# Edge parts of 28, 28, 27 and 21 steps with four blocks in the last, and TensorE's batch order of ranks, messages, sums

### Which function is being tuned?

```python
x = x + _L0_gnn_ref(_layernorm(x), W, bias, src, dst, edge_weight)
x = x + _L0_ffn_ref(_layernorm(x)[None], ...)[0]

def _L0_gnn_ref(x, W, bias, edge_row, edge_col, edge_val):
    h = x @ W
    msgs = h[edge_col] * edge_val[:, None]
    return jax.ops.segment_sum(msgs, edge_row, num_segments=N_NODES) + bias
```

### What does the change do?

The parts get 28, 28, 27 and 21 steps. Each tile has four blocks and one extra block in the last part, and five and one in the others; which tiles have the extra block is set by part (28, 28, 28 and 22 tiles). The last part's steps each sum five tiles of the part before instead of four. Rows below 448 of a tile, instead of below 416, are not cleared, and one clear of 28 extra blocks is dropped. In TensorE's queue, a batch's ranks (of the next batch) come ahead of its messages. In the diff `closes(k, j)` replaces `j == 25` also where the other engines test for the end of a part.

```diff
-FLOOR = 416
+FLOOR = 448
+STEPS = (28, 28, 27, 21)
+FIRST_STEP = (0, 28, 56, 83, 104)
+CHUNKS = (5, 5, 5, 4)
+EXTRA_FIRST = (0, 25, 51, 76)
+EXTRA_COUNT = (28, 28, 28, 22)
...
+def closes(k, j):
+
+    return j == STEPS[k] - 1
...
+        def fast_items(s0, j, bt):
+
+            def number(m):
+                return s0 + m + min(m // 5, EXTRAS) if m >= 0 else s0 - 1
+
+            def extra_number(e):
+                return s0 + 6 * e + 5 if e >= 0 else s0 - 1
+
+            slots = ((0,), (1, 2), (3,), (4,))
+            todo = []
+            for m in (5 * (j - 1) + r for r in slots[bt]):
+                if m < NT:
+                    todo.append(("main", m // 4, m % 4, number(m), number(m - 2) + 1, number(m - 4) + 1))
+            if bt == 3 and j <= EXTRAS:
+                todo.append(("extra", j - 1, 4, extra_number(j - 1), extra_number(j - 2) + 1, extra_number(j - 2) + 1))
+            return todo
...
                 for bt in range(GROUPS_A_STEP):
+                    if not (k == PARTS - 1 and closes(k, j) and bt == 3):
+                        ranks(q if bt < 3 else q + 1, (bt + 1) % 4)
                     message(q, bt)
-                    if not (k == PARTS - 1 and j == 25 and bt == 3):
-                        ranks(q if bt < 3 else q + 1, (bt + 1) % 4)
                     for item in items_back(k, j, q, bt, 1):
                         aggregate(*item)
...
-                if k == 1 and j == EXTRAS + 1:
-                    clear_space(act, kit, 1, kit.extra0[3], EXTRA, MAIN * P, P)
...
-                    for m in range(MAIN if n < NT else 2):
+                    for m in range(LAST_CHUNKS if n < NT else 2):
                         last = t_.matmul(agg_ps[i % RING][:, 0 if n < NT else m, :], lhsT=hot[:, i % RING, m, :], rhs=data[:, m, 0:D],
-                                         start=(m == 0 or n >= NT), stop=(m == MAIN - 1 or n >= NT))
+                                         start=(m == 0 or n >= NT), stop=(m == LAST_CHUNKS - 1 or n >= NT))
...
                 def make_hot(i):
                     n = order[i]
-                    m = MAIN if n < NT else 2
+                    m = LAST_CHUNKS if n < NT else 2
```

More of the change, by code:

```diff
@@ L125, in build_constants @@
     for k in range(PARTS):
-        last = g.memset(kit.limit[:, k, kit.extra0[k]:kit.extra0[k] + EXTRA], float(STRIDE))
+        if CHUNKS[k] < MAIN:
+            g.memset(kit.limit[:, k, 0:EXTRA_FIRST[k]], float(CHUNKS[k] * P))
+        last = g.memset(kit.limit[:, k, EXTRA_FIRST[k]:EXTRA_FIRST[k] + EXTRA_COUNT[k]], float((CHUNKS[k] + 1) * P))
     g.memset(kit.limit[:, PARTS, :], float(FLOOR))
@@ L151, in build @@
     assert Q <= P and OVER < RUN_EDGES and TAIL == 2 and GROUPS == 24 and SG % 2 == 0 and STAIL == 1
-    assert Q == PARTS * 26 and NT == 98
+    assert Q == FIRST_STEP[PARTS] and NT == 98 and EXTRA_FIRST[-1] + EXTRA_COUNT[-1] == NT
     kit = Kit()
@@ L160, in build @@
     kit.KEPT, kit.SLOTS, kit.SG = KEPT, SLOTS, SG
-    kit.PQ = Q // PARTS
     kit.ROWLEN = D + 1
-    kit.extra0 = [round(k * (NT - EXTRA) / (PARTS - 1)) for k in range(PARTS)]
+    kit.extra0 = EXTRA_FIRST
     kit.xn_dram = nc.dram_tensor("xn_rows", [NT * P, D], F32, kind="Internal").ap()
@@ L167, in build @@
     kit.rel_dram = nc.dram_tensor("rel_rows", [Q, STEP_RUNS, RUN_EDGES], BF16, kind="Internal").ap()
-    SPACE = NT * STRIDE + kit.PQ * STEP_RUNS * RUN_EDGES
+    SPACE = NT * STRIDE + max(STEPS) * STEP_RUNS * RUN_EDGES
     kit.space = [nc.dram_tensor(f"space{i}", [SPACE, kit.ROWLEN], F32, kind="Internal").ap() for i in range(2)]
@@ L488, in _ @@
             for k in range(1, PARTS):
-                last = vec.tensor_scalar(past[:, k - 1:k], col[:], float(k * kit.PQ), float(P), ALU.is_ge, ALU.mult)
+                last = vec.tensor_scalar(past[:, k - 1:k], col[:], float(FIRST_STEP[k]), float(P), ALU.is_ge, ALU.mult)
             st.wait(last)
@@ L544, in spread @@
     space, base, ROWLEN = kit.space, kit.base, kit.ROWLEN
-    N, D, Q, PQ, NT = kit.N, kit.D, kit.Q, kit.PQ, kit.NT
+    N, D, Q, NT = kit.N, kit.D, kit.Q, kit.NT
     GROUPS_A_STEP, RUN_GROUPS = kit.BATCHES, CH // BATCH
@@ L568, in spread @@
         extra_rows = sb(c, "extra_rows", [P, 2 * ROWLEN])
-        bad = hot[0:1, :, :, :].rearrange("o b m e -> o (b m e)")[:, 0:(2 * PARTS + 2) * NT].rearrange("o (a h) -> o a h", h=NT)
+        bad = hot[0:1, :, :, :].rearrange("o b m e -> o (b m e)")[:, 0:(PARTS + 4) * NT].rearrange("o (a h) -> o a h", h=NT)
         rank_bank = [ps(f"rank_ps{i}", [P, 2 * D]) for i in range(2)]
@@ L607, in steps @@
             for k in range(PARTS):
-                q0 = k * PQ
+                q0 = FIRST_STEP[k]
                 body(k, 0, q0)
@@ L623, in steps @@
                         body(0, j, j)
+                    for j in range(25, STEPS[0]):
+                        body(0, j, j)
+                elif k == PARTS - 1:
+                    for j in range(1, STEPS[k]):
+                        body(k, j, q0 + j)
                 else:
@@ L630, in steps @@
                         body(k, EXTRAS + 2, q)
-                body(k, 25, q0 + 25)
+                    for j in range(25, STEPS[k]):
+                        body(k, j, q0 + j)
         def items(k, j, q, bt):
@@ L637, in items @@
                 return []
-            i = q - k * PQ - 1
+            if k == PARTS - 1:
+                return fast_items(s0, j, bt)
+            i = q - FIRST_STEP[k] - 1
             if j <= EXTRAS:
@@ L642, in items @@
                 return [main, ("extra", i, 4, s + 1, s - 3, s - 3)] if bt == 3 else [main]
-            if j < 25 or bt < 2:
+            if j < 25 or j == 25 and bt < 2:
                 s = s0 + 5 * EXTRAS + 4 * (i - EXTRAS) + bt
@@ L647, in items @@
             return []
+        def fast_items(s0, j, bt):
[11 more added lines that the diff above has]
+            return todo
         def items_back(k, j, q, bt, back):
+            if k == PARTS - 1:
+                n = 4 * j + bt - back
+                return items(k, n // 4, q, n % 4) if n >= 4 else []
             if bt >= back:
                 return items(k, j, q, bt - back)
-            before = {1: 0, 2: 1, EXTRAS + 1: EXTRAS, EXTRAS + 2: EXTRAS + 1, 25: EXTRAS + 2}.get(j, 0)
+            before = {1: 0, 2: 1, EXTRAS + 1: EXTRAS, EXTRAS + 2: EXTRAS + 1, 25: EXTRAS + 2, 26: 25, 27: 26}.get(j, 0)
             return items(k, before, q - 1, bt - back + 4) if j > 0 else []
@@ L682, in load_run @@
                     for b in range(2):
-                        sp.wait_ge(kit.h_stored[b], 16 * (q - 1))
+                        sp.wait_ge(kit.h_stored[b], 16 * (min(q - 1, 25 - b) if isinstance(q, int) else q - 1))
                     hold(kit, sp)
-                if isinstance(q, int) and q == PQ and g == 0:
+                if isinstance(q, int) and q == FIRST_STEP[1] and g == 0:
                     sp.wait_ge(kit.h_stored[0], 16 * (NODES - NODES // 2))
@@ L711, in body @@
                     for b in range(GROUPS_A_STEP):
-                        sp.wait_ge(scattered[b], 16 * BATCH * k * PQ)
+                        sp.wait_ge(scattered[b], 16 * BATCH * FIRST_STEP[k])
                 for bt in range(GROUPS_A_STEP):
@@ L715, in body @@
                         load_rows(k, *item)
-                    if not (j == 25 and k == PARTS - 1):
+                    if not (closes(k, j) and k == PARTS - 1):
                         if bt % 2 == 1:
-                            load_run(k if j < 25 else k + 1, q + 1, bt // 2)
+                            load_run(k + 1 if closes(k, j) else k, q + 1, bt // 2)
                         else:
@@ L828, in group @@
             def group(k, j, q, bt):
-                last = k == PARTS - 1 and j == 25
+                last = k == PARTS - 1 and closes(k, j)
                 if not (last and bt >= 2):
@@ L879, in _ @@
             st.rebase(extra)
-            vec.memset(bad[:, 0:PARTS, NT - 1:NT], 0.0)
-            vec.tensor_scalar(bad[:, 0:PARTS, 0:NT - 1], counts[:, 0:PARTS, 0:NT - 1], float(FLOOR), None, ALU.is_lt)
-            st.wait(vec.tensor_tensor(bad[:, PARTS:, :], counts[:], kit.limit[:], ALU.is_gt))
+            vec.memset(bad[:, 0:2, NT - 1:NT], 0.0)
+            vec.tensor_scalar(bad[:, 0:2, 0:NT - 1], counts[:, 0:2, 0:NT - 1], float(FLOOR), None, ALU.is_lt)
+            st.wait(vec.tensor_tensor(bad[:, 2:, :], counts[:], kit.limit[:], ALU.is_gt))
             st.wait(vec.tensor_reduce(worst[:], bad.rearrange("o a h -> o (a h)"), op=ALU.max, axis=AX.X))
@@ L987, in body @@
                 for bt in range(GROUPS_A_STEP):
-                    if not (k == PARTS - 1 and j == 25 and bt == 3):
-                        part = (k if j == 25 else PARTS + (j == 15) if k == 0 and j in (9, 15) else None) if bt == 2 else None
+                    if not (k == PARTS - 1 and closes(k, j) and bt == 3):
+                        part = (k if closes(k, j) else PARTS + (j == 15) if k == 0 and j in (9, 15) else None) if bt == 2 else None
```

(23 more changed lines are left out.)

### What did one profiled run look like?

How to read it: one execution, slowest core, us unless ns; L and a number is a source line. 1 busy time by engine, 2 the same in 40 slices (tenths; PEclk the granted TensorE clock), 3 DMA queues, 4 the chain that set the end, 5 groups by cost and what they waited for, 6 DMA issues and landing times. The chain is left out here.

```text
span 2859.5 us, 52031 instructions
## 1 busy us (share of the span) xinstructions
PE 2272.0 (79%) x12659; PEld 1831.5 (64%) x12659; DVE 1930.6 (68%) x4335; ACT 1193.1 (42%) x3509; POOL 1889.0 (66%) x1856
## 2 busy tenths in 40 slices
PE   3776677677988788789888868888884999449997
PEld 2555555456867676667676656767663788339996
DVE  3666666656776676677776666767663899866664
ACT  2666666643444344444444444444442122122221
POOL 0777677776777677777777777777776255452443
PEclk8999899979999999999999999999997999659999
DMA  8899998999988997889898979899984999711232
GB/s 240 256 276 280 279 270 250 262 255 291 312 275 292 286 283 232 269 281 291 279 285 265 278 219 295 279 289 281 277 268 151 332 354 355 274 46 30 45 47 37
DMA packets 313487, 705.24 MB, mean 247 GB/s; under 512 B 45435, under 2 KB 158732, under 8 KB 313082
## 3 DMA queue, kind: packets, MB, share of 16 engines
q1 hardware_dynamic: 172682, 400.23, 47.7%
q0 software_dynamic: 89264, 231.89, 24.8%
q10 hardware_dynamic: 51445, 72.02, 8.7%
HBM read 378.97 MB, written 325.00 MB: 246 GB/s over the span
## 5 line engine op out<-in xcount | busy, mean ns | idle before, releaser
L1055 POOL DMA_INDIRECT space<-msg,put_row x1664 | 1602.2, 963 | 589.6 <-issue 419.0
L925 PE MATMUL agg_ps<-held_rows,hot 128*128 128x256 f32 x2940 | 713.1, 389 | 61.5 <-DVE base L782 61.4
L914 PE MATMUL msg_ps<-window_high,pick 128*128 128x256 f32 x1664 | 505.4, 332 | 196.2 <-ACT msg L982 98.5
L982 ACT ACTIVATE msg<-msg_ps,cur 128x256 f32<-128x256 f32 x1664 | 648.3, 476 | 0.0
L925 PEld LDWEIGHTS agg_ps<-held_rows,hot 128*128 128x128 f32 x2940 | 539.8, 192 | 140.4 <-DVE base L782 59.5
L914 PEld LDWEIGHTS msg_ps<-window_high,pick 128*128 128x128 f32 x1664 | 329.3, 198 | 293.7 <-ACT msg L982 210.5
L958 ACT ACTIVATE before_sum<-rank_ps,share_bias,share_scale 128x98 bf16<-128x98 f32 x412 | 178.3, 433 | 738.7 <-PE rank_ps L900 729.9
L915 PE MATMUL msg_ps<-window_low,pick 128*128 128x256 f32 x1664 | 436.6, 291 | 0.0
L825 DVE SCALAR_TENSOR_TENSOR put_row<-edges,rank 128x4 int32<-128x4 f32 x416 | 67.4, 162 | 463.2 <-DMA space<-msg,put_row 448.2
L915 PEld LDWEIGHTS msg_ps<-window_low,pick 128*128 128x128 f32 x1664 | 332.1, 200 | 5.3
L817 DVE TENSOR_TENSOR found<-rank_ps,home 128x392 f32<-128x392 f32 x416 | 233.3, 561 | 141.6 <-ACT before_sum L958 141.4
(11 more groups left out here) (211 smaller groups left out, 2800.3 us busy)
## 6 DMA issues: line engine op xcount, KB each, us to landing
held_rows<-space SPq DMA_DIRECT2D x360, 642.5 KB, 6.3
rel<-rel_rows SPq DMA_DIRECT2D x208, 256.0 KB
window<-h_rows SPq DMA_DIRECT2D x208, 128.0 KB
space<-msg,put_row POOLq DMA_INDIRECT x1664
space<-zero ACTq DMA_DIRECT2D x14, 1799.0 KB
more_rows<-space SPq DMA_DIRECT2D x32, 642.5 KB, 6.3
space<-zero ACTq DMA_DIRECT2D x11, 1574.1 KB, 11.4
out<-base SPq DMA_DIRECT2D x1, 12416.0 KB
```

The lines of the kernel that those rows point to most:

```text
L914: t_.matmul(msg_ps[half][:, i, :], lhsT=pick[:, g, e0:e0 + P], rhs=high[:, g, :], start=True, stop=False)
L925: last = t_.matmul(agg_ps[ring % 2][:, 0, :], lhsT=hot[:, ring % 2, m, :], rhs=data[:, m, 0:D], start=(m == 0), stop=(m == MAIN - 1))
L982: last = act.activation(msg[:, bt, kk, 0:D], msg_ps[half][:, i, :], ACT.Copy, scale=cur[:, g, WGT, k0 + kk:k0 + kk + 1])
L1055: pool.indirect_dma_start(out=space[k % 2], out_offset=bass.IndirectOffsetOnAxis(ap=put_row[:, bt, kk:kk + 1], axis=0), in_=msg[:, bt, kk, ...
```

### How long did it take before?

| what | value |
|---|---|
| time, median of 3 runs | 2869.19 us (2868.78 to 2871.39) |
| profiled execution, its own time | 2861.24 us |
| span of its profile | 2859.5 us |
| PE busy in the span | 2272.0 us |
| DVE busy | 1930.6 us |
| POOL busy | 1889.0 us |
| ACT busy | 1193.1 us |
| bytes moved by DMA | 705.24 MB, mean 247 GB/s |

### Did it help?

The edit cost 2.4% of the run time.

The changed kernel takes 2936.86 us (median of four runs, 2933.49 to 2942.79) against 2868.99 us for the kernel before beside it: a ratio of 1.0238, 95% interval 1.0218 to 1.0258, which is 68 us slower. The profiled execution spans 2932.6 us, 73.1 us more than before. The experiments have the kernel before beside them at 2854.5 us (2855.3 us beside the last of them, which ran on another chip than the rest), so their times are compared as ratios.

The account below looks back on a forecast made before the run. GpSimd was taken to bound the scatter stage, and VectorE, in place of TensorE, the closing stage. Gains of 8, 26 and 3 us less a 3 us charge gave 34 us, so 2835 us, range 2814 to 2852.

Parts of the forecast that it names:

- GpSimd sets the pace of the scatter stage: While parts are scattered, GpSimd issues 79 scatters in quiet hundreds of microseconds, whatever TensorE does.
- TensorE's order in a batch lies off that path: In the scatter stage, messages that are ready sooner only wait longer for GpSimd; no gain was claimed.
- The last part costs 3 us: Last part of 21 steps, five tiles a step: about 525 matmuls in 100 us needed, 3 us charged.
- The strongest way to end slower: Dense last part 10% below GpSimd's pace for 420 us, closing tiles gain nothing: about 2903 us; slower overall given 0.03.
- Fewer clears give 8 us ahead of the last part: Scatter stage, where GpSimd fell below its pace: fewer clears take some 10 MB away, a gain of 8 us.
- A closing tile falls from 2.22 to about 1.95 us: Closing stage: VectorE becomes the limit, a tile gains 0.27 us, 98 tiles gain 26 us.
- Three pairs fewer give 3 us: Closing stage, wholly on the path: three pairs of extra blocks fewer give about 3 us.
- The terms behind the scatter stage: Closing stage: 26 us from 98 faster tiles and about 3 us from three pairs of extra blocks fewer.

### Why was the prediction wrong?

The prediction was 2835 us, range 2814 to 2852, and the kernel came out at 2936.86 us, 2.4% slower than before instead of 1.2% faster. The main cause of the outcome: in the last part, whose steps sum five tiles instead of four, one batch holds two tiles, and over buffers two deep TensorE and VectorE then wait for each other once per step. GpSimd, left without messages, fell from 79 scatters in 100 us to 59, and the scatter stage ended 110.7 us later. With VectorE's additions moved to the start of a batch in that part, and nothing else altered, GpSimd was back at 79 to 80 and the time at 0.9884 of the kernel before.

Point by point:

- *GpSimd sets the pace of the scatter stage, and TensorE's order in a batch lies off that path.* Right in the kernel before: with the new order alone the ratio was 0.9995. But it holds only while nobody else is slower; in the last part the pace passed to the TensorE and VectorE circle. There the changed kernel with the old order came out at 1.0335 of the kernel before, with the new one at 1.0238.
- *The last part costs 3 us, because it needs about 525 matmuls in 100 us and an earlier stretch held 542.* This is the step that failed: in place of 3 us the last part cost some 117 us (an estimate: the scatter stage ended 110.7 us later, although the changed kernel had been five scatters, 6 us, ahead at 1800 us). The load was judged about rightly: with the additions moved the last part ran 540 matmuls and 314 to 319 GB/s at GpSimd's full pace. What failed is the inference from throughput. The stretch with 542 matmuls had them one tile to a batch, with every buffer coming free a batch ahead of its next use. The change's slots put the second and third tile of a step in one batch. TensorE's accumulators are two deep, so the third tile's sum needs, within a single batch, the addition of the first. That addition stood in VectorE's queue behind the fourth tile's one-hot matrix and three instructions for the edges (`found`, `pick` and a reduction). And that matrix, its buffers being two deep as well, needed TensorE's sum of the second tile. In a step of the trace TensorE stood still for 3.49 us there, VectorE for 2.68 us ahead of that and for 3.23 us behind it, and GpSimd for 5.68 us: the next messages stood behind the third tile's sum in TensorE's queue, while the row numbers had been ready for 7.5 us. The diff and the code around it show all of this beforehand: the waits in `fast_items` name the tile two before, `slots` has a pair, and VectorE adds between `found` and `put_row`.
- *The strongest way to end slower was put as a dense last part 10% below GpSimd's pace, about 2903 us.* The place was right. The reason (density, at 317 GB/s) was wrong, as the last part moved 236 to 255 GB/s from 1800 to 2200 us; the size was too small, as 59 instead of 79 is 25%; and the closing tiles gained all the same.
- *Fewer clears give 8 us ahead of the last part.* By 1800 us the changed kernel had issued 1353 scatters, the one before 1348; five scatters at 1.27 us (100 us over 79) are 6 us. The size is near, but the cause is not shown: the kernel before with the new order alone, which has every clear, had issued 1355 by then, and the changed kernel with the additions moved, the same up to the last part, 1358.
- *A closing tile falls from 2.22 to about 1.95 us, because VectorE takes over as the limit.* From the first to the last of the 98 additions it was 214.4 us before and 191.5 us after, 2.21 and 1.97 us per tile over 97 steps. VectorE's compare went from 801 to 670 ns (665 estimated), and VectorE was busy 98.75 of 100 us. Right; 23 us instead of 26.
- *Three pairs fewer give 3 us.* The stage from the counts' comparison to the first addition went from 55.3 us (2183.1 to 2238.4) to 41.4 us (2293.8 to 2335.2), 14 us. Mis-sized, but much of it is borrowed: before, GpSimd still issued scatters some 18 us past that comparison; after, having been starved, it was done about 8 us past it. In the run with VectorE's additions moved first, GpSimd was behind again and this stretch took 51.4 us (2171.8 to 2223.2), which is 4 us less than the 55.3 us before.

With the failed step repaired by that move of the additions, 0.9884 of 2868.99 us would be 2836 us, where 2835 was predicted. The terms behind the scatter stage carry that: 23 and 4 us, where 26 and 3 were forecast. That it comes within 1 us is partly luck, as the 8 us ahead of the last part are not shown.

That an addition whose sum was done a batch earlier (at 1999.2 us, the addition starting at 2006.13 us) had to wait with the matrix ahead of it is VectorE's queue taking its instructions in order, as these rows show it. The Trainium skill, "TensorE: Matmul & The Clock Gate", in the table at its head, has VectorE as a strict queue, first in, first out. The trace agrees: the fourth tile's matrix waited 2.68 us for TensorE, and nothing behind it ran in that time.

### What carries over to other kernels?

When work is packed more densely, compare not only the load of each engine with a stretch that held as much, but write down, for the fullest slot, which buffer each instruction takes over and where in the other engine's queue the release stands. Here two-deep buffers with one tile to a batch left TensorE waits of at most 1.0 us for the addition; two tiles in one batch turned two relaxed waits into a circle, and no engine's busy share showed it. The first remedy cost nothing here and gave the whole loss back: put the instruction that releases something ahead of those that wait for something. And where the profile puts idle time down to `issue`, count the instructions to see which input of the waiting engine came last.

### What did the runs show of the hardware?

The idle time was paid for twice. The granted clock of TensorE around one of the mutual waits in the changed kernel (length of the stretch, busy us and instructions of PE, PEld, DVE, ACT and POOL, then the granted clock, the DMA share and GB/s):

```profile
2003.00:2005.00 2.00, 0.20 (x1) 0.00 (x0) 1.68 (x3) 0.00 (x0) 1.39 (x3) 1.00 0.94 322
2005.00:2007.00 2.00, 0.31 (x2) 0.32 (x3) 2.00 (x5) 0.00 (x0) 1.70 (x2) 1.00 1.09 418
2007.00:2008.50 1.50, 1.50 (x7) 1.28 (x6) 0.08 (x1) 0.00 (x0) 1.11 (x2) 0.77 1.00 387
2008.50:2010.00 1.50, 1.50 (x5) 0.96 (x5) 0.00 (x0) 0.00 (x0) 0.00 (x0) 0.50 0.81 305
2010.00:2012.00 2.00, 2.00 (x12) 1.33 (x11) 0.82 (x1) 0.40 (x2) 0.00 (x0) 0.69 0.46 116
```

TensorE idled for 3.49 us up to 2006.69 us; the clock then fell from 2.4 to 1.2 GHz (1.00 to 0.50) while it was summing the step's third tile, and rose again after 2010 us. The ten matmuls of the third tile took 3.51 us where those of the second had taken 2.32 us, and the first rank matmul 0.61 us where it is 0.37 us in the following batch (2016.16 us). In all 19 steps with this wait TensorE idled 3.48 to 3.49 us and the third tile then took 3.35 to 4.61 us. Against 2.32 us each, an estimate of what the lower clock added there is 35 us, of the some 117 us by which that part was held up; no run separates it from the idle time. With VectorE's additions moved first the last part has a granted clock of 0.98 to 1.00, against 0.88 to 0.92 here. The Trainium skill, "TensorE: Matmul & The Clock Gate", section "What's actually happening", says that the default state of this clock is throttled and that activity releases it. The rows agree.

In the closing stage a tiny instruction of VectorE, `shift` on 128x4 elements, takes a median of 1156 ns and between 161 and 2132 ns. Two rows of the changed kernel's timeline show one of them beside an instruction of GpSimd:

```profile
2438.11 2.35 POOL L1300 TENSOR_TENSOR base<-base,xn 128x1024 f32<-128x1024 f32 x1
2439.33 1.15 DVE L1352 SCALAR_TENSOR_TENSOR shift<-mv,std 128x4 f32<-128x4 f32 x1
```

It ends at 2440.48 us, and GpSimd's instruction at 2440.46 us. The same holds for all 23 of the 25 that take over 1 us: each ends 0.02 or 0.03 us after a GpSimd instruction that was running when it started. The one that overlaps none takes 161 ns. "SBUF — State Buffer" of the Trainium skill, under "Who interferes with whom", says that a VectorE instruction with two inputs in SBUF contends with a GpSimd instruction that reads SBUF. These rows agree; no run here moved either of the two to prove it. At 25 such instructions an estimate of what they wait is 25 us (25 times 1156 less 161 ns), in a stage that VectorE limits.
